# A decoder layer's joined loop: second layer norm paired with a later group norm, projection, router and shared product one round later

**Trace summary.** One profiled execution on the slowest core, in us unless ns is written; L12 is line 12 of the kernel. 1 busy time (PEld: TensorE's weight loads), 2 busy tenths in 40 slices (PEclk: granted clock), 3 DMA queues, 4 the chain that ended last, 5 costly groups with the idle time before them and its releaser, 6 DMA issues.

```text
span 1121.7 us, 32657 instructions
## 1 busy us (share of the span) xinstructions
PE 915.4 (82%) x9108; PEld 787.9 (70%) x9108; DVE 799.6 (71%) x2480; ACT 419.9 (37%) x1061; POOL 554.0 (49%) x747
## 2 busy tenths in 40 slices
PE   5999999998689999999983999999999999960000
PEld 4787887887578888888872888888888888850000
DVE  6777877877457777777765577676766766728995
ACT  3555555555245444444430222233222222321211
POOL 1122222222137777777772356565666566553553
PEclk9999999999889999999995899999999999985555
DMA  9466556555113333333343567777677777629993
GB/s 299 138 182 188 164 169 190 173 161 158 48 45 113 112 112 107 116 109 110 101 161 97 185 204 220 232 217 246 212 223 228 222 237 228 204 71 316 307 294 130
DMA packets 136189, 197.12 MB, mean 176 GB/s; under 512 B 18398, under 2 KB 111063, under 8 KB 136153
## 3 DMA queue, kind: packets, MB, share of 16 engines
q1 hardware_dynamic: 70376, 106.16, 30.8%
q0 software_dynamic: 20032, 51.55, 12.6%
q10 hardware_dynamic: 45744, 38.96, 12.3%
HBM read 105.76 MB, written 95.03 MB: 179 GB/s over the span
## 4 chain that ended last, share of the span: by engine, by line
PE 72%; DVE 8%; issue 6%; DMA 5%; ACT 4%; DVEq 1%; POOL 1%; ACTq 1%; SPq 0%; POOLq 0%
PE psum L786 10%; PE psum L763 8%; PE psum L723 7%; PE psum L544 5%; PE psum L780 5%; PE psum L767 5%; PE psum L796 4%; DMA arena<-expert_results 3%; PE psum L603 3%; PE psum L557 3%; PE psum L686 3%; PE psum L661 3%; PE psum L533 3%; PE psum L568 2%; PE psum L670 2%
## 5 line engine op out<-in xcount | busy, mean ns | idle before, releaser
L1090 POOL DMA_INDIRECT expert_results<-arena,udest x224 | 229.5, 1025 | 178.5 <-issue 146.8
L1072 POOL DMA_INDIRECT expert_rows<-row,dest x192 | 189.7, 988 | 55.3 <-issue 51.6
L1488 DVE COPY arena<-arena 128x896 f32 x224 | 131.0, 645 | 31.3 <-PE psum L767 28.2
L1046 POOL TENSOR_TENSOR xnb<-xn,c_bout 128x256 f32<-128x256 f32 x32 | 23.5, 734 | 210.1 <-DVE ln_r L1172 200.5
L786 PE MATMUL psum<-arena 128*128 128x128 f32 x896 | 116.6, 284 | 0.0
L786 PEld LDWEIGHTS psum<-arena 128*128 128x128 f32 x896 | 105.9, 194 | 9.8 <-issue 9.8
L985 ACT ACTIVATE arena<-psum 128x512 f32<-128x512 f32 x56 | 33.5, 598 | 210.1 <-PE psum L767 174.1
L763 PE MATMUL psum<-arena 128*128 128x256 f32 x448 | 110.3, 389 | 0.7 <-ACT arena L994 0.7
L1470 DVE COPY arena<-psum 128x512 f32<-128x512 f32 x112 | 72.2, 686 | 44.0 <-PE psum L796 40.2
L723 PE MATMUL psum<-x2t,c_sgu 128*128 128x128 f32 x768 | 96.9, 277 | 0.0
L723 PEld LDWEIGHTS psum<-x2t,c_sgu 128*128 128x128 f32 x768 | 94.1, 193 | 1.6
(11 more groups left out here) (204 smaller groups left out, 1968.4 us busy)
## 6 DMA issues: line engine op xcount, KB each, us to landing
expert_rows<-zeros SPq DMA_DIRECT2D x64, 536.0 KB, 4.9
arena<-expert_rows ACTq DMA_DIRECT2D x224, 134.0 KB
arena<-in_w_experts SPq DMA_DIRECT2D x64, 448.0 KB
arena<-expert_results SPq DMA_DIRECT2D x32, 768.0 KB, 5.5
xn<-in_x SPq DMA_DIRECT2D x32, 128.0 KB, 2.1
cbt<-in_ctx_t SPq DMA_DIRECT2D x32, 128.0 KB, 4.8
cn<-in_ctx SPq DMA_DIRECT2D x32, 128.0 KB, 2.0
xt<-in_x_t ACTq DMA_DIRECT2D x30, 128.0 KB, 4.9
```

What stands on the lines that cost most here:

```text
L1072: pool.indirect_dma_start(listd, bass.IndirectOffsetOnAxis(ap=dest[u][:, j:j + 1], axis=0), row[u][:], None).then_inc(sem(f"scatter{u}"), 16)
L1090: pool.indirect_dma_start(yd, bass.IndirectOffsetOnAxis(ap=udest[u][:, v:v + 1], axis=0), uy[:, 4 * u + v, :], None, bounds_check=T * K - ...
L1488: dve.tensor_copy(uw[:, 4 * u + v, :], ring[:, bass.ds(e & (WS - 1), 1), :].rearrange("p a n -> p (a n)"))\
```

**Timings so far.**

| | before |
|---|---|
| time, median of 3 | 1124.89 us (1118.89 to 1129.55) |
| profiled execution: its own time, its span | 1123.54 us, 1121.7 us |
| PE, DVE, ACT, POOL busy over the span | 82%, 71%, 37%, 49% |
| 470 to 560 us (joined loop): PE, DVE, ACT, POOL busy | 83.37, 69.05, 42.08, 69.93 of 90 us |
| TensorE clock granted there | 1.00 |

**Computes.**

```python
x = _layernorm(x + attn(x))
# block 2: retention against the context, group norm, gate
O = jnp.einsum('hst,bthe->bshe', A, V).reshape(b, s, dim)
Y = (O - mu) / jnp.sqrt(var + GN_EPS) * gn_gamma + gn_beta
x = _layernorm(x + (jax.nn.relu(x @ wg_w) * Y) @ wo_w)
# block 3: router, top 6 of 64 experts, and a shared expert
probs = jax.nn.softmax(x @ gate_w.T)
topk_w, topk_idx = jax.lax.top_k(probs, 6)
routed_out = sum of the chosen experts' silu(x @ w1) @ w2, weighted
g, u = jnp.split(x @ shared_gate_up.T, 2, axis=-1)
shared_out = jax.nn.silu(g) * u @ shared_down.T
x = _layernorm(x + routed_out + shared_out)
```

**Change tried.** The second layer norm's column of the shared power moves from tile p-1 to tile p-2 of the group norm. The projection `c_project` moves from lag 1 to lag 2, and with it the residual and its statistics, the router (2 to 3), the top-6 stages, the ranks and page stages (3 to 4), the scatter (4 to 5). The shared expert's up products move from lag 3 to 4 and its down product from 4 to 5. On PE the down product, which stood between the ranks and the retention output, now ends the round; the projection now stands before the transposes. On DVE the shared expert's elementwise stages stand first in the round. The deepest lag on DVE and POOL is now 6, on PE 5, on ACT 4, so PE and DVE unroll eight rounds at each end where they unrolled four; POOL unrolls eight and ACT four, as before.

```diff
--- before.py
+++ after.py
@@ -681,7 +681,7 @@
             def c_project(k, u):
                 t = 2 * k + u
                 pe.wait_ge(*ev("gt_done", t))
-                pe.wait_ge(*ev("xsh_done", t - 3))
+                pe.wait_ge(*ev("xsh_done", t - 4))
                 for c in range(2):
                     q = pe.matmul(ps_cr, gt[u][:, c, :], wo[:, c, :], start=c == 0, stop=c == 1)
                 q.then_inc(sem("cr_ready"), 1)
@@ -729,14 +729,14 @@
                 t = 2 * k + u
                 pe.wait_ge(*ev("sh_done", t))
                 pe.wait_ge(*ev("xsh_done", t - 1))
-                pe.wait_ge(*clipped("ln2_sum", t + 2))
+                pe.wait_ge(*clipped("ln2_sum", t + 3))
                 for m in range(SC):
                     q = pe.matmul(ps_sd, sh[u][:, m, :], sdn[:, m, :], start=m == 0, stop=m == SC - 1)
                 q.then_inc(sem("sd_ready"), 1)
 
-            tiles(pe, [(0, c_z_gate), (3, two(ranks)), (4, two(shared_down)), (0, two(c_out)), (1, two(c_transpose)),
-                       (2, x2_transpose), (3, two(shared_up(0))), (2, two(router)), (1, two(c_project)),
-                       (3, two(shared_up(1)))], ways=4)
+            tiles(pe, [(0, c_z_gate), (4, two(ranks)), (0, two(c_out)), (2, two(c_project)), (1, two(c_transpose)), (3, x2_transpose),
+                       (4, two(shared_up(0))), (3, two(router)), (4, two(shared_up(1))),
+                       (5, two(shared_down))], ways=4)
 
 
             pe.wait_ge(*paged("taken", NT - 1))
@@ -910,8 +910,8 @@
                 act.wait_ge(*ev("scattered", t - 4))
                 act.wait_ge(*ev("xsh_done", t - 4))
                 act.activation(row[u][:, D + K:ROW], slot(places, t), ACT.Copy)
-                act.wait_ge(*ev("pair_done", t + 1))
-                own = (u + 1) % 2
+                act.wait_ge(*ev("pair_done", t + 2))
+                own = u % 2
                 act.activation(row[u][:, 0:D], ln["ln2", u % 2][0][:], ACT.Identity, bias=pair_sh[own][:, 1:2],
                                scale=pair_rs[own][:, 1:2]).then_inc(sem("ln2_done"), 1)
 
@@ -959,9 +959,9 @@
                 act.wait_ge(*ev("sg_done", t - 2))
                 act.activation(th[u], ps_g, ACT.Tanh, scale=0.5).then_inc(sem("th_done"), 1)
 
-            tiles(act, [(3, two(top6_negative)), (0, two(z_evac)), (3, two(w_exp)), (3, top6_float), (0, two(w_evac)),
-                        (1, two(group_apply)), (2, apply2), (1, two(scale_shift)), (2, two(x2t_evac)), (3, two(th_g)),
-                        (2, two(lg_evac))], ways=4)
+            tiles(act, [(4, two(top6_negative)), (0, two(z_evac)), (4, two(w_exp)), (4, top6_float), (0, two(w_evac)),
+                        (1, two(group_apply)), (3, apply2), (1, two(scale_shift)), (3, two(x2t_evac)), (3, two(lg_evac)),
+                        (4, two(th_g))], ways=4)
 
 
             act.preload_act_table(ACT.Silu)
@@ -1051,9 +1051,9 @@
 
             def pair_rstd(t, u):
                 pool.wait_ge(*clipped("gn_ve", t))
-                pool.wait_ge(*ev("ln2_ve", t - 1))
+                pool.wait_ge(*ev("ln2_ve", t - 2))
                 pool.wait_ge(*ev("gn_done", t - 2))
-                pool.wait_ge(*ev("ln2_done", t - 3))
+                pool.wait_ge(*ev("ln2_done", t - 4))
                 pool.tensor_tensor(pair_rs[u][:], pair_ve[u][:], mhalf[:].to_broadcast([P, 2]), ALU.pow)\
                     .then_inc(sem("pair_pow"), 1)
 
@@ -1062,8 +1062,8 @@
 
             def scatter(k, u):
                 t = 4 * k + u
-                if isinstance(t, int) and t == NT - 3:
-                    pair_rstd(NT, NT % 2)
+                if isinstance(t, int) and NT - 4 <= t <= NT - 3:
+                    pair_rstd(t + 4, t % 2)
                 pool.wait_ge(*ev("ln2_done", t))
                 pool.wait_ge(*ev("dest_done", t))
                 pool.wait_ge(*ev("tope_done", t))
@@ -1076,7 +1076,7 @@
                 pool.wait_ge(sem(f"scatter{u}"), 16 * K * (k + 1))
                 pool.sem_inc(sem("scattered"), 1)
 
-            tiles(pool, [(1, pair), (4, scatter), (5, scatter_end)], ways=4)
+            tiles(pool, [(1, pair), (5, scatter), (6, scatter_end)], ways=4)
 
 
             pool.wait_ge(sem("tables"), 1)
@@ -1259,7 +1259,7 @@
 
             def pair_product(t, u):
                 dve.wait_ge(*clipped("gn_nm", t))
-                dve.wait_ge(*ev("ln2_nm", t - 1))
+                dve.wait_ge(*ev("ln2_nm", t - 2))
                 dve.wait_ge(*ev("pair_pow", t))
                 dve.tensor_tensor(pair_sh[u][:], pair_nm[u][:], pair_rs[u][:], ALU.mult).then_inc(sem("pair_done"), 1)
 
@@ -1346,8 +1346,8 @@
                 dve.tensor_tensor(fill[:], after[:], need[:], ALU.subtract).then_inc(sem("page_steps"), 1)
 
             def page_beyond(k, u):
-                if isinstance(k, int) and 2 * k + u == NT - 2:
-                    pair_product(NT, NT % 2)
+                if isinstance(k, int) and NT - 3 <= 2 * k + u <= NT - 2:
+                    pair_product(2 * k + u + 3, (u + 1) % 2)
                 dve.wait_ge(*paged("start", 2 * k + u))
                 dve.scalar_tensor_tensor(jump[:], offset[:], float(CHOSEN + P), pages[u][:], ALU.is_ge, ALU.mult)                   .then_inc(sem("page_steps"), 1)
 
@@ -1400,13 +1400,14 @@
                 dve.wait_ge(*ev("ln2_done", t))
                 dve.tensor_tensor(slot(xall, t), ps_sd, row[u][:, 0:D], ALU.add).then_inc(sem("xsh_done"), 1)
 
-            tiles(dve, [(3, two(page_offsets)), (3, two(page_need)), (3, two(page_start)), (3, two(page_filled)),
-                        (1, pair_shift), (3, two(page_beyond)), (3, two(page_taken)), (3, two(page_base)),
-                        (3, two(page_place)), (3, two(page_moved)), (4, add_shared), (3, two(page_top)),
-                        (0, two(group_sums)), (3, destinations), (0, two(group_mean)), (1, two(gated)),
-                        (0, pair_in("gn", 0, 0)), (3, two(shared_gate)), (2, two(top6)), (1, two(residual2)),
-                        (2, two(top6_only)), (2, two(top6_index)), (1, two(sums2)), (2, two(top6_out)), (1, two(mean2)),
-                        (2, two(top6_mask)), (1, pair_in("ln2", 1, 1)), (3, two(shared_mul))], ways=4)
+            tiles(dve, [(5, two(shared_gate)), (6, add_shared), (5, two(shared_mul)), (4, two(page_offsets)),
+                        (4, two(page_need)), (4, two(page_start)), (4, two(page_filled)), (1, pair_shift),
+                        (4, two(page_beyond)), (4, two(page_taken)), (4, two(page_base)), (4, two(page_place)),
+                        (4, two(page_moved)), (4, two(page_top)), (0, two(group_sums)),
+                        (2, two(residual2)), (4, destinations), (0, two(group_mean)), (2, two(sums2)),
+                        (0, pair_in("gn", 0, 0)), (2, two(mean2)), (1, two(gated)), (2, pair_in("ln2", 1, 2)),
+                        (3, two(top6)), (3, two(top6_only)), (3, two(top6_index)), (3, two(top6_out)),
+                        (3, two(top6_mask))], ways=4)
 
 
             steps = [0]
```

**Outcome.** New time over old: 1.0745, so slower.

The kernel after takes 1208.17 us (median, 1204.39 to 1210.89), the one before 1124.27 us in the same comparison: ratio 1.0745, 95% interval 1.072 to 1.077, so 84 us slower. The forecast was slower, 1168 us.

The account below looks back on a forecast made before the run. The prediction took PE to fill nearly all of each 8.57 us round. It summed 1125 + 43 (empty gap) + 3 (drain) - 2 (looser pairing) = 1169 us, and forecast 1168 us, range 1146 to 1186.

Parts of the forecast that it names:

- The gap: On PE between ranks and retention output: moving the down product out leaves 1.99 us empty, 1.55 us per round, 43 us.
- The sum: Whole kernel: 1125 + 43 + 3 - 2 = 1169 us, from the time before, empty gap, extra drain round and looser pairing.
- PE's work is the same: On PE in the joined loop: work stays unchanged, so the emptied gap lengthens a round by 1.55 us.
- Extra drain round 3 us: In the drain: one extra round, bound by latency, costs some 3 us more.
- looser pairing 2 us back: Layer norm's way through projection, residual, statistics and power: freeing it returns 2 us, since L670 doesn't wait for it.
- The other side: Joined loop: less DVE and ACT backlog shrinks the gap, POOL sets the floor; about 1119 us; over 1% faster 0.04.

**Why the prediction was right in direction and wrong in size.**

**The main cause of the 84 us is twofold.** An empty gap on PE in every round cost 43 us, and a reload of DVE's loop code in every pass of four rounds cost 35 us. The first was forecast, the second was not. With both undone the kernel took 1130.4 us, a ratio of 1.0051 (1.0026 to 1.0076) to the one before. The split holds for this order of undoing: in the kernel before, which has no such gap, the same misplacement of DVE's loop cost 49 us.

**The gap: right in mechanism, and its size in part by luck.** The prediction read from the chain that the retention output starts 1.99 us after the ranks, for DVE's page stages and ACT's group-norm apply lie between, and that the shared down product had filled 1.55 us of it. It said that moving this product to the end of the round leaves the gap empty, for 28 x 1.55 = 43 us. In the trace after, the gap is 2.00 us. With DVE's code reloads out of the way, putting the down product back (and with it one addition on DVE) took the time from 1173.2 to 1130.4 us: 43 us. But the 1.55 us were too much, for the busy time of a product overlaps that of the next: in the trace after, a down product is busy for 1.46 us from 544.34 us, and the next product starts at 545.63, 1.29 us later. The prediction's own rows give a gap of 1.99 us with 0.66 us of waiting in it, so 1.33 us of cover, and the chain after gives the down product 1.30 us. Undisturbed rounds with the gap alone took 9.88 us for 8.57, which makes 28 x 1.31 = 37 us. The rest came from TensorE's clock, for which the sum had nothing: with the gap alone the granted clock over 360 to 560 us was 0.97 where it was 1.00 before, and 7 of 27 rounds took about 11.5 us.

**The sum: wrong, a term was missing.** The sum had no term for what the deeper unrolling does to DVE's code. The change unrolls DVE's list for eight rounds at each end where it was four, and the sum counted only the extra round of the drain. But the unrolled rounds stand ahead of the loop in DVE's program and push its body from instruction 458 to 612. There each pass of four rounds fetched four to five loads of 8 KB, and DVE stood up to 6.1 us at the jump back. Two kernels show that the place does it. The kernel before, with nothing changed but 26 idle instructions ahead of the loop, so that its body lay as in the kernel after modulo 128 instructions, took 1173.0 us (ratio 1.044, 1.0372 to 1.0509) and stalled six times for 34.2 us. With 74 idle instructions it took 1126.9 us. And 48 idle instructions in the kernel after brought it from 1208.2 to 1173.2 us.

**Why six stalls of 4.9 us cost more than their 29.4 us.** PE waits through each, and behind them the granted clock fell to 0.50 (1.2 GHz): after a wait of PE of 7.0 us, up to 554.2 us, twelve matmuls of the up product took 2.45 us, where the next twelve, at 1.00 again, took 1.56 us. "PE's work is the same", said the prediction; the count of matmuls is, but PE's busy time over the whole kernel rose from 915.4 to 938.6 us. The Trainium skill, page "TensorE: Matmul & The Clock Gate", section "What's actually happening", has the same two levels of the clock, and the lower one after idle time. The trace agrees: 0.50 behind those 7.0 us.

**Extra drain round 3 us, looser pairing 2 us back: both too small, and they nearly cancel.** With the product put back and the code shifted, 6.1 us are left above the kernel before. The profiled executions of the two, 4.2 us apart, show where. From the last retention output to the last scatter it is 42.3 us for 36.5: the deeper drain costs 5.8 us, not 3. From the first output to the last it is 257.0 us for 262.1, so 5.1 us come back, and they come at the start, where the pipeline fills faster; from tile 4 on the 27 rounds take 2.7 us more. Whether the looser pairing or the new order of the stages makes the start faster isn't shown. The first output is 1.8 us later, and what follows the last scatter takes 1.7 us longer. These are single executions, and the ten runs of the kernel before spread over 10.7 us, so none of these differences is sure by itself.

**The other side, that the pairing pays.** The forecast gave it 1119 us at best, since the six scatters of a tile and the power nearly fill POOL's round. It didn't come about: with the two losses out of the way a pass has rounds of 8.69 us where it had 8.57. In the running loop the pairing with an older tile freed nothing that the retention output waits for, as forecast.

**What the instruction loads obey stays partly open.** The Trainium skill, page "Runtime: NRT & Kernel Launch", section "Instruction fetch mechanics", says that most engines hold 32 KiB of instructions, fetched ahead in sequence in blocks of 16 KiB, and that a taken branch whose target isn't held forces a fetch before the engine goes on. The trace agrees with the last part. It differs in the size: the instruction queue q14 carried 0.24 MB in 29 packets in 330 to 620 us, 8 KB each. A body of 270 instructions is 17 KB, three or four such loads. It stalled when it began at place 100 modulo 128 and didn't at 74, 20 or 22. One reading fits all the placements that were run: the stall comes when the body reaches into a fourth load and one more is fetched ahead of it, if the program itself begins some 15 to 27 instructions into a load. That is argued, not shown; no run looked for the border.

**What to carry to other kernels.**

In a round that one engine fills, find in the chain the stretch from its hand-over to its next wait, and name the work that covers it: taking that work away costs, every round, the length that it has in the chain (not its summed busy time), and perhaps some of the clock besides, and another product put there may only uncover the wait that it was covering. When a change alters what is unrolled ahead of a hardware loop, compare the packets on the instruction queues within the loop and look for idle time put down to "issue" at the jump back; a shift by some dozens of idle instructions tells whether the place of the loop is at fault.

**What the runs showed of the hardware that was not expected.**

- The same loop of the same 269 instructions on DVE, moved by 26 instructions, went from 3 packets of instructions in 230 us (330 to 560 us) to 27, and the kernel from 1124 to 1173 us. Moved by 74, it had 3 packets again and took 1127 us.
- A jump back of DVE's loop cost 0.4 us with its code at hand (2.0 us in five) and 4.9 us with it reloaded (29.4 us in six). In one such stall, from 545.0 to 551.1 us, three of the four loads around it started.
- With one wait of PE of 2.0 us per round the granted clock was 0.97 over 360 to 560 us; with two waits, of 1.0 and 0.6 us, in rounds of nearly the same length it was 1.00.
- Two waits in a row on DVE became one instruction in the compiled program: 52 added waits moved the loop by 26 places, 96 by 48 and 148 by 74.
